# Items prepared in two groups instead of three, narrower mask products and a new order, in a decoder layer on 8 cores

## The chip, the cores and the metric

The kernel runs on 8 cores of one Trainium2 chip. Every core computes 4 of the 32 items; no core waits for another. The time is the device time of the slowest core in microseconds (us), as the median of several runs. The profile is that of one execution, on its slowest core (core 3).

## What is computed

Each item is 128 tokens of width 128, in fp32. One layer is applied, with three residual additions (cut to what matters):

```
x = x + attn(layernorm(x))            # 16 heads of 8, its own layernorm with gamma and beta inside,
                                      # causal mask: col <= row and col >= row - 32
x = x + xattn(layernorm(x), ctx, ctx) # 16 heads, keys and values are ctx itself, no mask that cuts
x = x + ffn(layernorm(x))             # gate and up (128 -> 512), relu(gate)^2 * up, down (512 -> 128);
                                      # activations rounded to 8 bits, weights to -1, 0, 1
# attn: xn = (x - mu) * rsqrt(var + eps) * gamma + beta; qkv = xn @ W_qkv.T
#       softmax(mask(q k^T / sqrt(8))) v, then @ W_out.T, + its input
```

## The kernel before

Tokens lie on the 128 partitions, one item beside the other. Three stages follow each other for each item: the masked attention (steps with s), the attention to the context (steps with c), and the feed-forward part (steps with f, h, gate, up, dn). Softmax needs each row's greatest score, so scores are computed twice: a first product with queries on the partitions, whose row maxima VectorE takes, and a second, turned one with keys on the partitions, to which TensorE adds the negated maxima and of which ScalarE takes the exponentials.

The steps of a masked attention, in the program's names and the lines of the kernel before:

- **Preparation of a group of items**: `sstats` (mean and variance, VectorE), `spow` (L463, L466: the reciprocal deviation, ScalarE), `z` (L882), `zT` (L720: TensorE turns z), `xn` (L473: ScalarE copies it out of PSUM with gamma and beta), `qp` and `k0` or `kp` (L729: queries and keys), `v` (L739), and the copies `qtake` (L479), `ktake` (L484), `vtake` (L489) on ScalarE. GpSimd computes `sbase` (the residual).
- **Keys of one head slot each**: for the groups below `EARLY` VectorE makes them out of PSUM (`sk1`, L888); for the others ScalarE copies the keys (`ktake`) and GpSimd makes them (`sk2`, L373).
- **First scores** `s1` (L592, L598, L611), their **maxima** `smax` (L896, in two halves), `snT` (L656, turned), `sntake` (L505), **second scores** `s2` (L622 mask, L628 scores), `sneg` (L667: less the maxima), `sexp` (L513: exponentials, two halves), `spv` (L690: weights times values, two halves), `stake` (L520), `sOT` (L703), `snorm` (L907, L909), `sOn`, `sonT`, `sP` (L760), `x1` (L919).

The context attention has the same steps with c (`c1` is L638, `c2` L647, `cmax` L896); its keys `ck1` (L379) and values `cv` (L384) are made by GpSimd, which also rounds the feed-forward weights (`wround`). `warm` (L712) are fillers: products of zeros that nothing reads.

The 4 items of a core are prepared in three groups, items 0, 1, and 2 with 3:

```
GROUPS = [(0, 1), (1, 2), (2, B)]
```

In `s1` the mask is put into PSUM ahead of the scores, by products of a small identity with the mask rows: for each of 4 banks one product 128 columns wide (`unit`, L592), and one that overwrites the first 32 rows (`ident_4`, L598): 8 products per item. `s2` puts its mask in with 16 products of 32x32 tiles (L622).

The order of all steps is a table written by hand, `ORDER_TEXT`: every engine runs its own steps in the table's order, and each word such as `s1.0.2@0123` names the step, its part, its item (or group) and the PSUM banks. A step waits until the banks' last readers are done. gamma and beta come by their own transfer (`affine`), issued by ScalarE; all other loads are issued by SyncE.

Of the kernel before, what the change touches and what calls it, by code (L numbers as in the profile page):

```python
# [50 lines left out]
sstats.0.0 seen.0.0@0 warm.4.0@7 spow.0.0 sbase.0.0 warm.5.0@7 seentake.0.0 z.0.0 sbase.1.0 zT.0.0@0 warm.6.0@7
sbase.2.0 xn.0.0 cfill.0.0 k0.0.0@0 qp.0.0@1 sk1.0.0 warm.7.0@7 qtake.0.0 sstats.0.1 s1.0.0@6701 sstats.0.2 spow.0.1
sbase.0.1 s2.0.0@2345 smax.0.0 spow.0.2 sbase.1.1 smax.1.0 sbase.2.1 sbase.0.2 z.0.1 snT.0.0@0 z.0.2 sntake.0.0
zT.0.1@1 xn.0.1 sneg.0.0 sbase.1.2 zT.0.2@0 sexp.0.0 wsum.0.0 qp.0.1@1 v.0.0@6 ck1.0.0 v.0.1@7 vtake.0.0 sexp.1.0
k0.0.1@2 spv.0.0@6 sbase.2.2 sk1.0.1 qtake.0.1 wcross.0.0@3 xn.0.2 ck1.1.0 spv.1.0 wmean.0.0 vtake.0.1 s1.0.1@4501
stake.0.0 ck1.2.0 s2.0.1@2367 smax.0.1 ck1.3.0 wround.0.0 smax.1.1 kp.0.2@4 wround.1.0 snT.0.1@5 qp.0.2@0 sntake.0.1
cv.0.0 ktake.0.2 sOT.0.0@1 qtake.0.2 sneg.0.1 sk2.0.2 snorm.0.0 v.0.2@4 sexp.0.1 sOn.0.0@5 sk2.0.3 sonT.0.0 sexp.1.1
s1.0.2@0123 spv.0.1@5 wround.2.0 smax.0.2 vtake.0.2 spv.1.1 wround.3.0 smax.1.2 s1.0.3@6701 stake.0.1 wround.4.0
s2.0.2@4523 smax.0.3 wround.5.0 smax.1.3 wround.6.0 sOT.0.1@6 snT.0.2@7 wround.7.0 snT.0.3@0 snorm.0.1 sP.0.0@1
sntake.0.2 sntake.0.3 x1.0.0 sneg.0.2 wround.8.0 xstats.0.0 sexp.0.2 s2.0.3@6701 xpow.0.0 sexp.1.2 xq.0.0 sneg.0.3  # L60
spv.0.2@4 sexp.0.3 spv.1.2 sOn.0.1@5 stake.0.2 cT.0.0@2 sonT.0.1 cqtake.0.0 sOT.0.2@4 sexp.1.3 sP.0.1@5 snorm.0.2
c1.0.0@6723 x1.0.1 xstats.0.1 sOn.0.2@5 spv.0.3@4 cmax.0.0 xpow.0.1 sonT.0.2 spv.1.3 sP.0.2@5 stake.0.3 cmax.1.0
c2.0.0@0167 xq.0.1 cnT.0.0@4 sOT.0.3@2 x1.0.2 cntake.0.0 cT.0.1@3 snorm.0.3 cqtake.0.1 cneg.0.0 xstats.0.2 cexp.0.0
c1.0.1@4523 xpow.0.2 cexp.1.0 sOn.0.3@0 cpv.0.0@1 cmax.0.1 sonT.0.3 cpv.1.0 cmax.1.1 c2.0.1@6745 ctake.0.0 xq.0.2
cOT.0.0@1 cnT.0.1@0 sP.0.3@2 cnorm.0.0 cntake.0.1 cT.0.2@3 x1.0.3 cneg.0.1 cqtake.0.2 x2.0.0 xstats.0.3 cexp.0.1
c1.0.2@0123 fstats.0.0 xpow.0.3 centre.0.0 cexp.1.1 cpv.0.1@6 cmax.0.2 fpow.0.0 cpv.1.1 cmax.1.2 c2.0.2@4501 ctake.0.1
xq.0.3 cnT.0.2@2 cOT.0.1@3 fmax.0.0 cntake.0.2 cT.0.3@6 fprod.0.0 cnorm.0.1 cqtake.0.3 cneg.0.2 inv.0.0 cexp.0.2
fac.0.0 c1.0.3@6723 shift.0.0 x2.0.1 cpv.0.2@4 cexp.1.2 cmax.0.3 xqT.0.0@5 xqtake.0.0 cmax.1.3 gate.0.0@5 c2.0.3@0167
relu.0.0 fstats.0.1 square.0.0 cnT.0.3@5 up.0.0@2 centre.0.1 fpow.0.1 cntake.0.3 cpv.1.2 gated.0.0 cneg.0.3 ctake.0.2
hmax.0.0 cexp.0.3 cOT.0.2@4 warm.8.0@5 hinv.0.0 yscale.0.0 cnorm.0.2 cexp.1.3 cpv.0.3@0 fmax.0.1 x2.0.2 hfac.0.0  # L70
inv.0.1 fprod.0.1 fstats.0.2 hshift.0.0 cpv.1.3 fac.0.1 centre.0.2 fmax.0.2 ctake.0.3 hT.0.0@6 shift.0.1 inv.0.2
fac.0.2 cOT.0.3@7 fpow.0.2 shift.0.2 xqT.0.1@0 cnorm.0.3 xqtake.0.1 xqT.0.2@4 htake.0.0 lx2.0.3 fprod.0.2 gate.0.1@5
centre.0.3 up.0.1@0 relu.0.1 fmax.0.3 dn.0.0@1 fstats.0.3 warm.9.0@7 xqtake.0.2 inv.0.3 square.0.1 fac.0.3 gate.0.2@4
fpow.0.3 lshift.0.3 up.0.2@5 relu.0.2 gated.0.1 xqT.0.3@6 warm.10.0@7 xqtake.0.3 fprod.0.3 square.0.2 hmax.0.1
# [979 lines left out]
```

## Time and profile before

| | us |
|---|---|
| median of 3 runs | 70.25 (70.23 to 70.27) |
| the profiled execution | 70.06 |
| its span on core 3, the slowest | 68.3 |
| spans of the other cores | 66.9 to 67.6 |
| busy: TensorE, VectorE, ScalarE, GpSimd | 57.7, 43.9, 41.3, 33.9 |

The span runs from the first to the last instruction of a core; the execution's time is 1.76 longer. Busy times of TensorE include the depth of its pipeline, so 85% busy does not mean that it is full. The masked attention fills the span from about 8 to 33 us, the context attention from 31 to 55, the feed-forward part the end.

### The profile page before, as it was taken

The page shows a single profiled execution, that of the slowest core. Times are in us where ns is not written, and L with a number is a line of the kernel's source. Part 1 is how long each engine was busy: PE and PEld are TensorE (multiplying, and loading weights), DVE is VectorE, ACT ScalarE, POOL GpSimd, SP SyncE. Part 2 cuts the span into 40 slices and gives each one's busy share as a digit, 9 for nine tenths or more (in the row PEclk, how much of TensorE's full clock was granted, in tenths as well). Part 3 has the DMA queues.
Part 4 walks back from the last instruction along what each step waited for, and adds up shares of the span by engine and source line. Part 5 has one row for each costly group of instructions (what it writes and reads, how often), then busy time and mean ns, then how long its engine had stood idle before and what let it go on. Part 6 is the DMA issues. An engine that isn't in the chain of part 4 may idle for free.

```text
span 68.3 us, 2549 instructions; the slowest of 8 cores (66.9 to 68.3 us)
## 1 busy us (share of the span) xinstructions
PE 57.7 (85%) x1026; PEld 35.1 (51%) x1026; DVE 43.9 (64%) x126; ACT 41.3 (61%) x84; POOL 33.9 (50%) x98
## 2 busy tenths in 40 slices
PE   3958999899997999989987998998798688796830
PEld 1204449666774676864673583483364453323710
DVE  5540849843730756406795788894898878999550
ACT  3946340795069402996308628538886999997820
POOL 5454188998539887400401204707213867767300
PEclk9999999999999999999999999999999999999999
DMA  0799981000000000000000000000000000000022
GB/s 0 171 127 218 248 284 37 0 0 0 10 0 5 10 0 0 10 0 5 14 0 0 0 10 0 0 0 10 0 0 0 10 0 0 0 0 0 0 77 77
DMA packets 1595, 2.25 MB, mean 33 GB/s; under 512 B 304, under 2 KB 1200, under 8 KB 1584
## 3 DMA queue, kind: packets, MB, share of 16 engines
q1 hardware_dynamic: 1440, 2.10, 12.6%
q8 instruction: 8, 0.13, 0.7%
q10 hardware_dynamic: 144, 0.00, 0.1%
q14 instruction: 3, 0.02, 0.1%
HBM read 1.84 MB, written 0.26 MB: 31 GB/s over the span
## 4 chain that ended last, share of the span: by engine, by line
PE 47%; DVE 13%; issue 12%; ACT 12%; POOL 9%; DMA 4%; ACTq 0%; POOLq 0%; DVEq 0%
PE psum L647 7%; PE psum L628 6%; DVE c_neg L896 5%; ACT s_exp L513 4%; PE psum L611 4%; PE psum L729 4%; DMA x_in<-in_x 4%; PE psum L638 3%; PE psum L690 3%; PE psum L703 3%; PE psum L667 3%; DVE h_small L986 2%; PE psum L800 2%; PE psum L622 2%; POOL f_rstd L345 2%
## 5 line engine op out<-in xcount | busy, mean ns | idle before, releaser
L896 DVE TENSOR_REDUCE c_neg<-psum 128x8 bf16<-128x1024 f32 x8 | 9.4, 1220 | 2.7 <-PE psum L638 2.7
L513 ACT ACTIVATE s_exp<-psum 128x1024 f32<-128x1024 f32 x8 | 8.1, 1032 | 0.7 <-PE psum L667 0.5
L712 PE MATMUL psum<-zeros 128*128 128x512 bf16 x19 | 7.4, 484 | 1.2 <-DVE zeros L825 1.2
L896 DVE TENSOR_REDUCE s_neg<-psum 128x8 bf16<-128x512 f32 x8 | 5.2, 686 | 5.0 <-PE psum L611 5.0
L513 ACT ACTIVATE c_exp<-psum 128x1024 f32<-128x1024 f32 x8 | 7.9, 1021 | 0.3
L505 ACT CAST s_negT<-psum 128x128 bf16<-128x128 f32 x4 | 1.0, 268 | 8.2 <-PE psum L656 8.2
L628 PE MATMUL psum<-s_q,s_k 32*128 32x128 f32 x128 | 5.5, 316 | 0.0
L690 PE MATMUL psum<-c_exp,c_v 128*32 128x128 f32 x128 | 4.9, 278 | 0.6 <-ACT c_exp L513 0.5
L638 PE MATMUL psum<-c_k,c_q 32*128 32x512 f32 x32 | 4.6, 637 | 0.9 <-ACT c_q L496 0.4
L628 PEld LDWEIGHTS psum<-s_q,s_k 32*128 32x128 f32 x128 | 4.7, 219 | 1.1 <-issue 1.1
L343 POOL TENSOR_SCALAR c_var<-c_mv 128x1 f32<-128x1 f32 x4 | 0.8, 191 | 8.9 <-DVE c_mv L868 8.9
L647 PE MATMUL psum<-c_q,c_k 32*128 32x128 f32 x128 | 4.7, 283 | 0.3 <-DVE c_neg L896 0.2
L690 PEld LDWEIGHTS psum<-c_exp,c_v 128*32 128x32 f32 x128 | 3.1, 109 | 3.4 <-ACT c_exp L513 3.0
L647 PEld LDWEIGHTS psum<-c_q,c_k 32*128 32x128 f32 x128 | 3.9, 186 | 1.2 <-DVE c_neg L896 1.0
L690 PE MATMUL psum<-s_exp,s_v 128*32 128x128 f32 x128 | 4.5, 276 | 0.0
L611 PE MATMUL psum<-s_k,s_q 32*32 32x256 f32 x128 | 4.1, 444 | 0.0
L907 DVE RECIPROCAL s_rs<-psum 128x16 f32<-128x16 f32 x4 | 1.0, 258 | 4.3 <-PE psum L703 4.3
L690 PEld LDWEIGHTS psum<-s_exp,s_v 128*32 128x32 f32 x128 | 3.2, 109 | 0.8 <-issue 0.4
L729 PE MATMUL psum<-xnT,wqk 128*128 128x128 f32 (+1 forms) x12 | 3.3, 391 | 0.3 <-ACT xnT L473 0.2
L888 DVE TENSOR_TENSOR s_k<-psum,of_slot 128x512 f32<-128x512 f32 x2 | 1.4, 692 | 3.3 <-PE psum L729 3.3
L800 PE MATMUL psum<-ident,hidden 128*128 128x128 f32 x16 | 2.5, 279 | 1.1 <-ACT hidden L557 0.9
L505 ACT CAST c_negT<-psum 128x128 bf16<-128x128 f32 x4 | 1.1, 266 | 4.0 <-PE psum L656 4.0
(146 smaller groups left out, 139.5 us busy)
## 6 DMA issues: line engine op xcount, KB each, us to landing
w<-in_w_second SPq DMA_DIRECT2D x1, 896.0 KB, 7.7
c_kT<-in_ctx_t SPq DMA_DIRECT2D x1, 256.0 KB, 7.9
c_kn<-in_ctx_k SPq DMA_DIRECT2D x1, 256.0 KB, 8.1
out<-y_out SPq DMA_DIRECT2D x4, 64.0 KB, 1.6
x_in<-in_x SPq DMA_DIRECT2D x1, 192.0 KB, 3.4
wqk<-in_w_first SPq DMA_DIRECT2D x1, 128.0 KB, 2.9
x_in<-in_x SPq DMA_DIRECT2D x1, 64.0 KB, 2.7
affine<-in_w_affine ACTq DMA_DIRECT2D x1, 1.0 KB, 2.9
```

The lines of the kernel that those rows point to most:

```text
L505: nc.scalar.copy(negT[:, g, :], bank(turned, g)[:, 0:S]).then_inc(emptied[turned], 1)
L513: nc.scalar.activation(exp[:, g % EXPS, 2 * half:2 * half + 2, :], two_banks(scores, g, half), ACT.Exp, scale=SCALE).then_inc(emptied[scor ...
L611: last = mm(bank("s1", g, i)[by_head(c, BLOCK), 0:HPC * SEEN], s_q[rows, queries], s_k1[rows, g, :, first:first + SEEN], start=False, stop ...
L628: mm(bank("s2", g, i)[:, by_head(j, S)], s_k1[rows, g, j, :], s_q[rows, token(g)], start=False, stop=False, skip_group_check=True)
L638: last = mm(bank("c1", g, i), c_q[rows, g, :], c_k1[rows, :, token(g)], start=True, stop=True, skip_group_check=True)
L647: mm(bank("c2", g, i)[:, by_head(j, S)], c_k1[rows, j, token(g)], c_q[rows, g, :], start=(j == 0), stop=False, skip_group_check=True)
L667: last = mm(bank(second, g, i)[:, by_head(j, S)], ident_4[rows, j:j + 1].to_broadcast([RG, S]), negT[rows, g, :], start=False, stop=True, ...
L690: last = mm(to[VC * two:VC * (two + 1), by_head(i, S)], v[:, g].rearrange("p h c -> p (h c)")[:, first:first + VC], exp[:, g % EXPS, 2 * i ...
L712: mm(bank("warm", i), zeros[:, 0:128], zeros[:], start=True, stop=True, skip_group_check=True)
L729: mm(bank(step, p)[:, 0:len(each_of(p)) * S], weights, xnT[:, tokens_of(p)], start=True, stop=True, skip_group_check=True).then_inc(filled ...
L800: last = tr(bank("hT", g)[:, at], hidden[:, g, at], ident[:])
L896: V.tensor_reduce(neg[:, g, 2 * half:2 * half + 2, 0:HPC], two_banks(name, g, half)[:, :, 0:HPC * width] .rearrange("p i (j k) -> p i j k" ...
```

## The change

Items are prepared in two groups: item 0, then items 1 to 3 together. Only item 0's keys are made by VectorE; those of items 1, 2 and 3 by GpSimd out of one copy of three items. `s1` puts its mask in with 16 products of 32x32 tiles. `copies` takes the place of `unit` and is now only used by the single product that spreads the mask (`seen`). gamma and beta are two more columns of the first weights, and ScalarE issues no load. The table of the order is new throughout.

```
-GROUPS = [(0, 1), (1, 2), (2, B)]
+GROUPS = [(0, 1), (1, B)]
-EARLY = 2
...
-const.0.0 warm.0.0@7 negs.0.0 const.1.0 warm.1.0@7 slots.0.0 warm.2.0@7 slots.1.0 fill.0.0 sfill.0.0 warm.3.0@7
+const.0.0 warm.0.0@7 negs.0.0 fill.0.0 warm.1.0@7 slots.0.0 warm.2.0@7 sfill.0.0 const.1.0 warm.3.0@7 sstats.0.0
...
-        affine = sb("affine", [128, 2])
-        wqk = sb("wqk", [128, 2 * D])
+        w1 = sb("w1", [128, 2 * D + 2])
+        wqk, gam, bet = w1[:, 0:2 * D], w1[:, 2 * D:2 * D + 1], w1[:, 2 * D + 1:2 * D + 2]
...
-            act.dma_start(affine[:], w_affine).then_inc(affine_in, 16)
...
                 for i in range(CH):
                     rows = row_group(i)
-                    mm(bank("s1", g, i)[:, 0:HPC * SEEN], unit[rows, :],
-                       seen[rows, BAND:BAND + SEEN].unsqueeze(1).to_broadcast([RG, HPC, SEEN]),
-                       start=True, stop=False, skip_group_check=True)
-
-                for i in range(CH):
-                    rows = row_group(i)
-                    mm(bank("s1", g, i)[0:BLOCK, 0:HPC * SEEN], ident_4[rows, :],
-                       seen[rows, BAND + BLOCK:BAND + BLOCK + SEEN].unsqueeze(1).to_broadcast([RG, HPC, SEEN]),
-                       start=True, stop=False, skip_group_check=True)
+                    for c in range(BLOCKS):
+                        first = BAND if c else BAND + BLOCK
+                        mm(bank("s1", g, i)[by_head(c, BLOCK), 0:HPC * SEEN], ident_4[rows, :],
+                           seen[rows, first:first + SEEN].unsqueeze(1).to_broadcast([RG, HPC, SEEN]),
+                           start=True, stop=False, skip_group_check=True)
                 pe.wait_ge(emptied["qp"], GROUP_OF[g] + 1)
-                if g < EARLY:
-                    pe.wait_ge(emptied["k0"], g + 1)
+                if g == 0:
+                    pe.wait_ge(emptied["k0"], 1)
                 else:
-                    pe.wait_ge(s_k_alone, g - EARLY + 1)
+                    pe.wait_ge(s_k_alone, g)
...
-                    dve.wait_ge(ident_b_set, 2)
-                    V.tensor_copy(unit[:].rearrange("p (i r) -> p i r", r=BLOCK),
-                                  ident_4[:].unsqueeze(1).to_broadcast([128, CH, BLOCK])).then_inc(ident_b_set, 1)
+                    V.tensor_copy(copies[:].rearrange("p (i r) -> p i r", r=BLOCK),
+                                  ident[:, 0:BLOCK].unsqueeze(1).to_broadcast([128, CH, BLOCK])).then_inc(ident_b_set, 1)
```

Three places of the order matter for what follows. On TensorE, from the end of item 0's second scores (L628, now L619) to item 1's first scores. Before:

```order
L628 MATMUL psum<-s_q,s_k 128x128 x16
L656 MATMUL psum<-ident_b,s_neg 128x128
L720 MATMUL psum<-ident,z 128x128
L667 MATMUL psum<-s_negT,ident 128x128 x16
L720 MATMUL psum<-ident,z 128x128 x2
L729 MATMUL psum<-xnT,wqk 128x128
L739 MATMUL psum<-w,xnT 128x128 x2
L729 MATMUL psum<-xnT,wqk 128x128
L690 MATMUL psum<-s_exp,s_v 32x128 x8
L747 MATMUL psum<-wsum,ones 128x3
L690 MATMUL psum<-s_exp,s_v 32x128 x8
L592 MATMUL psum<-seen,unit 128x256 x4
```

And now:

```order
L619 MATMUL psum<-s_q,s_k 128x128 x16
L711 MATMUL psum<-ident,z 128x128 x3
L647 MATMUL psum<-ident_b,s_neg 128x128
L730 MATMUL psum<-w,xnT 128x128
L720 MATMUL psum<-xnT,w 128x384
L658 MATMUL psum<-s_negT,ident 128x128 x16
L738 MATMUL psum<-wsum,ones 128x3
L720 MATMUL psum<-xnT,w 128x384
L730 MATMUL psum<-w,xnT 128x128 x3
L589 MATMUL psum<-seen,ident 32x256 x16
L602 MATMUL psum<-s_k,s_q 32x256 x16
L681 MATMUL psum<-s_exp,s_v 32x128 x16
```

The projections of items 1 to 3 now all stand ahead of item 1's first scores, and item 0's products with the values (L681) behind them. On ScalarE, the same stretch, before:

```order
L505 CAST s_negT<-psum 128x128
L473 ACTIVATE xnT<-psum,affine 128x128
L513 ACTIVATE s_exp<-psum 128x1024
L489 COPY s_v<-psum 128x16x8
L513 ACTIVATE s_exp<-psum 128x1024
L479 COPY s_q<-psum 128x128
```

And now:

```order
L468 ACTIVATE xnT<-psum,w 128x384
L484 COPY s_v<-psum 128x16x8
L500 CAST s_negT<-psum 128x128
L479 COPY s_k<-psum 128x384
L508 ACTIVATE s_exp<-psum 128x1024
L474 COPY s_q<-psum 128x384
L508 ACTIVATE s_exp<-psum 128x1024
```

Item 0's exponentials now stand behind the copies of three items. Last, ScalarE around the last item's exponentials of the context attention (`c_exp` x2) and the copy `ctake` behind them (`c_oT`). Before:

```order
L505 CAST c_negT<-psum 128x128
L520 COPY c_oT<-psum 128x256
L513 ACTIVATE c_exp<-psum 128x1024 x2
L557 ACTIVATE hidden<-hidden,plus_round,h_small 128x512
L520 COPY c_oT<-psum 128x256
```

And now:

```order
L500 CAST c_negT<-psum 128x128
L527 ACTIVATE xr<-xc,plus_round,f_small 128x128
L508 ACTIVATE c_exp<-psum 128x1024 x2
L552 ACTIVATE hidden<-hidden,plus_round,h_small 128x512
L534 ACTIVATE xqT<-psum,minus_round 128x128
L515 COPY c_oT<-psum 128x256
```

One copy of item 1's feed-forward part (L534, `xqtake`) now stands ahead of the last item's `ctake`, and its `shift` (L527) ahead of the exponentials.

## Rows read from the trace of the kernel before

**Rows 1.** Spans and granted clock of the cores, slowest and fastest.

```profile
core 3: 68.3 us, clock 1.000
core 6: 66.9 us, clock 1.000
```

**Rows 2.** TensorE, single lines: name, ns min/median/max, first and last start.

```profile
L712 PE MATMUL psum<-zeros x19: 378/379/634, 1.2 to 62.6; 128*128 128x512 bf16 x19
...
L628 PE MATMUL psum<-s_q,s_k x12: 273/380/416, 11.3 to 11.7; 32*128 32x128 f32 x12
```

**Rows 3.** Chain that ended last, 5 to 17 us: start, us, what.

```profile
7.82 0.40 PE psum L592 x4
8.21 0.33 PE psum L598 x4
...
10.13 1.88 PE psum L628 x32
12.01 0.18 PE psum L656
...
12.53 0.43 PE psum L667 x16
...
14.55 0.57 PE psum L690 x16
15.13 0.31 PE psum L747 x2
15.44 0.57 PE psum L690 x16
16.02 0.22 PE psum L592 x4
16.24 0.22 PE psum L598 x4
```

**Rows 4.** The same chain, 18 to 25 us.

```profile
18.50 0.63 PE psum L729 x2
...
19.19 0.49 PE psum L729 x2
...
20.23 0.64 PE psum L739 x4
...
20.98 0.42 issue
...
24.96 1.10 PE psum L628 x32
```

**Rows 5.** Timeline: start, us, engine, line, operation, forms, count.

```profile
5.63 0.46 ACT L473 ACTIVATE xnT<-psum,affine 128x128 f32<-128x128 f32 x1 [0.84 <-PE psum L720]
5.99 0.72 ACT L451 CAST c_v<-zeros 128x612 f32<-128x612 bf16 x1
...
12.99 1.03 ACT L513 ACTIVATE s_exp<-psum 128x1024 f32<-128x1024 f32 x1
...
15.12 0.60 ACT L473 ACTIVATE xnT<-psum,affine 128x256 f32<-128x256 f32 x1
...
19.39 0.38 ACT L484 COPY s_k<-psum 128x256 f32<-128x256 f32 x1
...
19.91 2.04 POOL L373 TENSOR_TENSOR s_k<-s_k,of_slot 128x512 f32<-128x512 f32 x2 [1.95 <-ACT s_k L484]
```

**Rows 6.** Timeline of TensorE: 16 mask products of 32x32 tiles, and their weight loads.

```profile
24.11 0.55 PEld L622 LDWEIGHTS psum<-seen,ident 32*32 32x32 bf16 x16
...
27.35 0.44 PE L622 MATMUL psum<-seen,ident 32*32 32x512 bf16 x16
```

**Rows 7.** Page, costliest groups: ScalarE's copies of the turned maxima, and what they waited for.

```profile
L505 ACT CAST s_negT<-psum 128x128 bf16<-128x128 f32 x4 | 1.0, 268 | 8.2 <-PE psum L656 8.2
```

**Rows 8.** Timeline, the end: ScalarE and VectorE around the last item.

```profile
56.15 0.37 ACT L539 ACTIVATE xqT<-psum,minus_round 128x128 bf16<-128x128 f32 x1
...
58.40 0.69 DVE L981 TENSOR_TENSOR hidden<-hidden,psum 128x512 f32<-128x512 f32 x1
```

More of the change, by code:

```diff
@@ L49 @@
 ORDER_TEXT = """
-const.0.0 warm.0.0@7 negs.0.0 const.1.0 warm.1.0@7 slots.0.0 warm.2.0@7 slots.1.0 fill.0.0 sfill.0.0 warm.3.0@7
[L51 to L74, printed above, removed]
@@ new lines @@
+warm.4.0@7 slots.1.0 spow.0.0 sbase.0.0 warm.5.0@7 cfill.0.0 z.0.0 sbase.1.0 seen.0.0@0 zT.0.0@1 seentake.0.0
+sbase.2.0 warm.6.0@7 xn.0.0 k0.0.0@1 qp.0.0@0 sk1.0.0 warm.7.0@7 qtake.0.0 sstats.0.1 s1.0.0@6701 spow.0.1 sbase.0.1
+s2.0.0@2345 smax.0.0 z.0.1 sbase.1.1 smax.1.0 zT.0.1@6 sbase.2.1 snT.0.0@7 xn.0.1 v.0.0@0 wsum.0.0 vtake.0.0 kp.0.1@6
+sntake.0.0 ck1.0.0 cv.0.0 sneg.0.0 ktake.0.1 wcross.0.0@7 sexp.0.0 sk2.0.1 qp.0.1@0 wmean.0.0 v.0.1@1 qtake.0.1
+ck1.1.0 sexp.1.0 s1.0.1@2367 sk2.0.2 vtake.0.1 spv.0.0@0 smax.0.1 ck1.2.0 spv.1.0 sk2.0.3 smax.1.1 s1.0.2@4523
@@ new lines @@
+stake.0.0 s2.0.1@0167 wround.0.0 smax.0.2 wround.1.0 smax.1.2 ck1.3.0 snT.0.1@4 sOT.0.0@5 sntake.0.1 snT.0.2@2
+snorm.0.0 sntake.0.2 wround.2.0 sneg.0.1 sexp.0.1 s2.0.2@2345 wround.3.0 wround.4.0 sexp.1.1 sOn.0.0@0 wround.5.0
+sneg.0.2 spv.0.1@1 sexp.0.2 wround.6.0 spv.1.1 sonT.0.0 wround.7.0 stake.0.1 s1.0.3@6723 sexp.1.2 wround.8.0 sOT.0.1@1
+sP.0.0@0 smax.0.3 spv.0.2@4 snorm.0.1 spv.1.2 x1.0.0 sOn.0.1@5 xstats.0.0 stake.0.2 s2.0.3@6701 sonT.0.1 smax.1.3
+xpow.0.0 xq.0.0 sOT.0.2@2 snT.0.3@3 sP.0.1@5 snorm.0.2 sntake.0.3 cT.0.0@4 x1.0.1 sneg.0.3 cqtake.0.0 xstats.0.1
@@ new lines @@
+sexp.0.3 c1.0.0@2345 xpow.0.1 sexp.1.3 sOn.0.2@6 cmax.0.0 spv.0.3@7 sonT.0.2 spv.1.3 cmax.1.0 c2.0.0@0123 stake.0.3
+xq.0.1 sOT.0.3@7 cnT.0.0@6 sP.0.2@4 snorm.0.3 cntake.0.0 cT.0.1@5 x1.0.2 cneg.0.0 cqtake.0.1 xstats.0.2 cexp.0.0
+c1.0.1@6745 xpow.0.2 cexp.1.0 sOn.0.3@0 cmax.0.1 cpv.0.0@1 sonT.0.3 cpv.1.0 cmax.1.1 c2.0.1@2367 ctake.0.0 xq.0.2
+cOT.0.0@1 cnT.0.1@0 cT.0.2@4 cnorm.0.0 sP.0.3@5 cntake.0.1 cqtake.0.2 x1.0.3 cneg.0.1 x2.0.0 xstats.0.3 cexp.0.1
+c1.0.2@0145 fstats.0.0 xpow.0.3 centre.0.0 cexp.1.1 cpv.0.1@2 cmax.0.2 fpow.0.0 cpv.1.1 fmax.0.0 cmax.1.2 c2.0.2@6701
@@ new lines @@
+fprod.0.0 ctake.0.1 inv.0.0 xq.0.3 cnT.0.2@4 cOT.0.1@5 fac.0.0 cntake.0.2 cT.0.3@2 cnorm.0.1 shift.0.0 cneg.0.2
+cqtake.0.3 cexp.0.2 x2.0.1 c1.0.3@4523 fstats.0.1 cexp.1.2 centre.0.1 fpow.0.1 xqT.0.0@6 cpv.0.2@7 cmax.0.3 xqtake.0.0
+cpv.1.2 cmax.1.3 gate.0.0@6 ctake.0.2 c2.0.3@0145 relu.0.0 square.0.0 fmax.0.1 cnT.0.3@2 cOT.0.2@3 inv.0.1 fprod.0.1
+cntake.0.3 fac.0.1 up.0.0@6 cnorm.0.2 shift.0.1 cneg.0.3 gated.0.0 cexp.0.3 xqT.0.1@3 warm.8.0@7 warm.9.0@7 hmax.0.0
+x2.0.2 cexp.1.3 cpv.0.3@2 hinv.0.0 yscale.0.0 hfac.0.0 fstats.0.2 hshift.0.0 cpv.1.3 centre.0.2 fpow.0.2 fmax.0.2
@@ new lines @@
+xqtake.0.1 inv.0.2 hT.0.0@4 ctake.0.3 fac.0.2 fprod.0.2 shift.0.2 cOT.0.3@5 gate.0.1@2 htake.0.0 cnorm.0.3 xqT.0.2@3
+up.0.1@0 relu.0.1 lx2.0.3 dn.0.0@1 xqtake.0.2 centre.0.3 square.0.1 fmax.0.3 gate.0.2@3 fstats.0.3 up.0.2@2 relu.0.2
+warm.10.0@7 inv.0.3 fpow.0.3 fac.0.3 warm.11.0@7 lshift.0.3 square.0.2 gated.0.1 xqT.0.3@3 fprod.0.3 warm.12.0@7
+xqtake.0.3 hmax.0.1 gate.0.3@3 up.0.3@0 gated.0.2 relu.0.3 warm.13.0@7 warm.14.0@7 hinv.0.1 warm.15.0@7 yscale.0.1
+hmax.0.2 square.0.3 warm.16.0@7 warm.17.0@7 hfac.0.1 warm.18.0@7 yscale.0.2 hinv.0.2 gated.0.3 hshift.0.1 hfac.0.2
@@ L154, in is_free @@
                 if was == "kp":
-                    eng.wait_ge(emptied["kp"], item - EARLY + 1)
+                    eng.wait_ge(emptied["kp"], item)
                 else:
@@ L166, in build @@
         ident_4 = sb("ident_4", [128, BLOCK], BF16)
-        unit = sb("unit", [128, CH * BLOCK], BF16)
+        copies = sb("copies", [128, CH * BLOCK], BF16)
         seen_1 = sb("seen_1", [128, BAND + S], BF16)
@@ L581, in copy_seen @@
                 pe.wait_ge(masks_set, MASKS)
-                mm(bank("seen", 0)[:, 0:BAND + S], unit[0:BLOCK, :],
+                mm(bank("seen", 0)[:, 0:BAND + S], copies[0:BLOCK, :],
                    seen_1[0:BLOCK, :], start=True, stop=True).then_inc(filled["seen"], 1)
```

29 lines of the change are left out of this document (13 added, 16 removed).

## The prediction

> **What bounds the kernel now.** I read the list of the cores first: core 3 ends last, 1.4 us behind the fastest [rows 1]. Its profiled execution took 70.06 us, 0.19 under the median of 70.25; the sum below is made against 70.06, and its difference is taken over to the median. Next I read the chain that ended last. From 6 to 27 us nearly all of it is TensorE: its own work, one step behind the other, with single pieces of waiting such as the 0.42 us at 20.98 [rows 3, 4]. ScalarE stands idle there: its four copies of the turned maxima alone waited 8.2 us for TensorE [rows 7]. So in the masked attention a piece of TensorE's work taken away is time, and work that moves to ScalarE or GpSimd costs nothing until it is late. At the end VectorE works without a gap from 58.40 on [rows 8]: there the last item's start decides.
>
> One more thing has to be seen. The granted clock reads 1.00 on every core [rows 1], yet equal work takes twice as long early as late: a filler lasts up to 634 ns, the usual one 379 [rows 2]; the 32 passes of item 0's second scores take 1.88 us of the chain, item 2's 1.10 [rows 3, 4]. Single passes of that line go from 416 to 273 ns within the starts of 11.3 to 11.7 us [rows 2]. So core 3 works at the lower level, 1.2 GHz, until about 11.4 us and at the upper one behind that, though TensorE has been given fillers since 1.2 us.
>
> **The change, part by part.**
>
> *Start, until item 0's second scores.* No load, no step on item 0's path is added; what moves are the second filling on ScalarE (0.72 us, before at 5.99) and the copy of the mask behind it. They now stand ahead of `xn`. Before `xn` ScalarE stood idle for 0.84 us [rows 5]: room for the filling, hardly for the small one of 36 columns that comes with it. I take 0; bounds 0 and, if the whole filling came on top, +0.7. The transfer of gamma and beta that falls away and the two extra columns of the first weights lie beside other loads; first weights are needed only by the projections at 6.2: 0. Item 0's own mask falls from two blocks, 0.40 and 0.33, to one [rows 3]: 0.33 less at the lower level. The clock's rise need not come sooner, so behind it only half of that is left: second scores end at 11.87 instead of 12.01.
>
> *Preparation.* This is the part with a new wait. From 11.87 on: three transposes, some 0.5 to their end, 12.4. `xn` took 0.46 for one item and 0.60 for two [rows 5], so 0.74 for three: 13.15. `kp` for three items: two items took 0.49 in the stream and 0.63 behind other work [rows 4]; half as much again of the first, and 0.14 for the start, is 0.88: from 13.2 to 14.1. `ktake` took 0.38 for two, so about 0.47: 14.55. Only then item 0's exponentials begin, 1.55 later than the 12.99 of before [rows 5]. Queued behind `ktake` on GpSimd is `sk2` of item 1, 1.02 us (2.04 for two) [rows 5]: 15.6. TensorE meanwhile does `sneg` 0.43, `wcross` 0.31, `qp` 0.74 (1.5 times 0.49) and `v` 0.96 (1.5 times 0.64) [rows 3, 4]: 16.5. So the keys and exponentials lie under the projections, and item 1's first mask starts at 16.5 instead of 16.02. TensorE then still owes item 0's products with the values, 0.57 and 0.57 [rows 3], but no longer owes `kp`, `qp` and `v` of the last group, 0.63, 0.49 and 0.64 [rows 4]. Together 0.48 + 1.14 − 1.76 = **−0.14**, the start's gain included. Bounds: −0.6 (a pass of three costs little more than one of two) and +0.9 (ScalarE's 1.55 of delay less what its larger copies save: `xn` 0.46 and 0.60 become 0.74, the query and value copies save some 0.3 together).
>
> *Masks of items 1 to 3.* Two blocks of 0.22 each [rows 3] become one. The nearest row is the 16-product mask of the second scores: 16 products of 512 columns took 0.44 us from first start to last end [rows 6], little more than the length of one, so 16 tiles do run side by side. I take one block of 0.22 and save 0.22, three times: **−0.66**. The lower bound is that. The upper one is from the weight loads: behind other work 16 loads took 0.55 us [rows 6]; if the first scores had to wait for them, each item would lose 0.33 over the 0.22 taken, 0.11 more than before, or +0.33.
>
> A rule speaks against this part: the Trainium skill (TensorEngine Tiling (Array Packing), Instruction Overhead) gives each matmul about 60 cycles of overhead however few columns it has. By it, as an estimate, 8 products more would cost 8 x 25 ns = 0.2 us per item and the masks would save nothing. The row of 16 products in 0.44 us speaks against that reading for tiles that do not overlap.
>
> *Waits between 16 and 34 us.* By the new table's banks I find three: item 2's second scores for `snorm` of item 0, item 2's products with the values for its exponentials' second half, and the first `c1` for `x1`; some 0.3 each. Before there are three of the same size, the 0.42 at 20.98 [rows 4] the largest. Taken as equal; bounds ±0.5.
>
> *The end.* The last item's `ctake` now waits for one copy of item 1 more, 0.37 [rows 8], and `shift` of that item stands ahead of the exponentials; VectorE's unbroken work from 58.40 on moves with the last item. Some of it is covered by the exponentials: **+0.30**, between 0 and 0.6.
>
> Sum: −0.14 − 0.66 + 0.30 = **−0.50**: 69.56 against 70.06, and 69.75 against the median of 70.25.
>
> **The rivals.**
>
> 1. *ScalarE becomes the bound* (slower). Item 0's exponentials start 1.55 later, and items 1 to 3 wait for keys that go from TensorE over ScalarE to GpSimd. If the exponentials, not the projections, end last, the +0.9 from above takes the place of −0.14, and faster masks only lengthen a wait: 70.25 + 0.9 + 0.3 = 71.4; with half of that 70.8. It decides as soon as item 1's first scores start later than 17.0, 0.5 beyond my 16.5. For it: the chain `xn`, `kp`, `ktake`, exponentials is new and has no slack of its own. Against it: the 8.2 us that ScalarE waited [rows 7].
> 2. *The narrow products cost more than the wide ones* (slower): with +0.33 for the masks the sum is −0.14 + 0.33 + 0.30, or 70.75. It decides when a mask block of items 1 to 3 takes over 0.6 us. For it the loads' 0.55, against it the 0.44 of the products [rows 6].
> 3. *No change*: TensorE's saving turns into waits for VectorE's maxima and the end takes back the rest: 70.25.
> 4. *The clock rises sooner.* The first six fillers now follow one another without the mask product between them. If core 3 were at the upper level throughout item 0's scores, 1.88 would be 1.10 and the masks 0.22 [rows 3, 4]; core 6, which ends 1.4 earlier [rows 1], is then the mark: 69.75 − 1.4 = 68.35. Against it: before, TensorE was fed from 1.2 us on as well, and fillers still took 634 ns [rows 2].
>
> **How the numbers follow.** A measurement of this kernel can tell 0.2%, 0.14 us, from no change. My forecast: 0.62, with 69.1 to 70.1 as its own range. Rival 1: 0.14; rival 2: 0.10; rival 3: 0.09; rival 4: 0.05. The range is 68.9 to 70.9: it holds the forecast, rival 3, rival 2 and the nearer half of rival 1. Faster: the forecast and rival 4, less the forecast's slow edge, 0.65; slower: both rivals and a part of that edge, 0.25; the same: 0.10.
>
> **What would show it.** Right: a mask block of the first scores of about 0.2 to 0.3 us; item 1's first mask at 16.2 to 16.8 on a core whose clock rises at 11.4; the first `c2` about 0.8 us sooner than before, and the last `ctake` only some 0.5 sooner. Wrong: ScalarE without idle time between 14.5 and 27 us and TensorE waiting for exponentials there (rival 1), or mask blocks above 0.5 (rival 2).

## The result and the profile after

| | before | after |
|---|---|---|
| median, 4 runs each (us) | 70.26 (70.23 to 70.42) | 68.18 (67.47 to 68.71) |
| the profiled execution | 70.06 | 67.47 |
| its span on core 3, the slowest in both | 68.3 | 65.7 |
| spans of the other cores | 66.9 to 67.6 | 64.4 to 65.6 |

The ratio is 0.962, interval 0.9577 to 0.9662: faster by 3.8%. Runs more than 1.5% above the fastest of their kernel, or with one die at a lower clock, are left out of the ratios, though the medians hold them: two of the four after (68.6, 68.71), and below four of twelve with six fillers, four of six with wide masks (69.17 to 70.75) and one of twelve with groups and order alone (71.96). The predicted 69.75 had the direction; its range ended at 68.9, 0.7 above the time.

The two profiled executions, cut on core 3 at points that both have (starts of instructions, us):

| stretch, up to | before | after | its length moved by | predicted |
|---|---|---|---|---|
| item 0's z turned (L720, now L711) | 5.09 | 4.47 | −0.62 | 0 |
| item 0's first mask | 7.82 | 7.20 | 0 | 0 |
| item 1's first mask | 15.95 | 14.76 | −0.57 | +0.48 |
| item 0's queries for the context turned (L766, now L757) | 30.22 | 28.49 | −0.54 | −0.62 −0.66 |
| first exponentials of the context | 36.51 | 34.30 | −0.48 | 0 |
| the last item's exponentials | 52.20 | 49.78 | −0.21 | 0 |
| its `ctake` | 54.90 | 52.56 | +0.08 | +0.30 |
| its last product with the gate (L981, now L971) | 61.45 | 58.82 | −0.29 | 0 |
| the last output | 65.96 | 63.33 | 0 | 0 |
| sum | | | −2.63 | −0.50 |

So the gain is not where the prediction put it: 0.62 lies ahead of TensorE's first real work, and 0.9 behind the turning of item 0's queries. The start in the chain that ended last, core 3, before and after (start, us, what):

```profile
0.73 2.67 DMA x_in<-in_x
...
5.09 0.46 PE psum L720
```

```profile
0.73 2.05 DMA x_in<-in_x
...
2.80 0.30 DVE s_bn L864
...
4.47 0.46 PE psum L711
...
7.20 0.44 PE psum L589 x10
...
8.90 0.69 DVE s_neg L886
9.59 0.78 DVE z L872 x3
...
10.51 0.53 PE psum L711 x3
```

The chain begins with item 0's input. It landed 2.1 us after its issue, before 2.7. The list of the loads in the first 7 us of core 3 shows it, first before (name, queue, KB, us to landing; above them a queue's packets, MB, share), then after:

```profile
q10 hardware_dynamic: 144, 0.00, 1.1%
...
x_in<-in_x SPq DMA_DIRECT2D x1, 64.0 KB, 2.7
affine<-in_w_affine ACTq DMA_DIRECT2D x1, 1.0 KB, 2.9
```

```profile
x_in<-in_x SPq DMA_DIRECT2D x1, 64.0 KB, 2.1
```

The load of gamma and beta is 1 KB, but a queue of its own moved 144 packets beside the input. Over the cores the input took 2.1 to 2.7 us before and 1.8 to 2.1 after.

Then the clock. TensorE of core 2 and of core 3 after, the same program (start, us, engine, line, operation, forms, count, [idle before <- releaser]), and last core 3 before:

```profile
4.43 0.38 PE L703 MATMUL psum<-zeros 128*128 128x512 bf16 x1
5.25 0.68 PE L720 MATMUL psum<-xnT,w 128*128 128x128 f32 x4 [0.44 <-ACT xnT L468]
...
7.81 1.17 PE L619 MATMUL psum<-s_q,s_k 32*128 32x128 f32 x32
```

```profile
4.71 0.63 PE L703 MATMUL psum<-zeros 128*128 128x512 bf16 x1
5.58 1.19 PE L720 MATMUL psum<-xnT,w 128*128 128x128 f32 x4 [0.23 <-ACT xnT L468]
...
9.03 1.17 PE L619 MATMUL psum<-s_q,s_k 32*128 32x128 f32 x32
```

```profile
10.06 1.95 PE L628 MATMUL psum<-s_q,s_k 32*128 32x128 f32 x32
```

The same filler takes 0.38 on core 2 and 0.63 on core 3, the same four projections 0.68 and 1.19: core 2 was at the upper of the clock's two levels by 4.4 us, core 3 only when its second scores began, and still 2 us sooner than before [rows 2]. Below, a core "rises" when its products go from the longer to the shorter times. Cores 0 to 2, 4, 5 and 7 rose ahead of item 0's first scores, 3 and 6 behind them; before, none rose ahead of them.

The prepared group, core 3 after, first a row of TensorE's timeline and then the chain:

```profile
10.51 0.52 PE L711 MATMUL psum<-ident,z 128*128 128x128 f32 x3 [0.30 <-DVE z L872]
```

```profile
12.76 0.34 PE psum L658 x16
...
14.16 0.67 PE psum L730 x6
14.83 0.26 PE psum L589 x16
15.09 0.70 PE psum L602 x25
```

The order is as forecast: `xn`, keys, queries and values follow, item 1's mask comes behind them without a wait for ScalarE, and the mask's block is 0.26 where two of 0.22 stood [rows 3]. One wait is new: TensorE's second scores end at 10.20, and the three transposes wait 0.30 for VectorE's `z`, which stands behind half of the maxima.

The end, ScalarE and then VectorE of core 3 after, in the timeline:

```profile
52.31 0.37 ACT L534 ACTIVATE xqT<-psum,minus_round 128x128 bf16<-128x128 f32 x1
52.56 0.38 ACT L515 COPY c_oT<-psum 128x256 f32<-128x256 f32 x1
```

```profile
55.99 0.68 DVE L971 TENSOR_TENSOR hidden<-hidden,psum 128x512 f32<-128x512 f32 x1
...
57.31 0.68 DVE L971 TENSOR_TENSOR hidden<-hidden,psum 128x512 f32<-128x512 f32 x1
57.90 0.16 DVE L981 RECIPROCAL h_small<-h_small 128x1 f32<-128x1 f32 x1
...
58.82 0.69 DVE L971 TENSOR_TENSOR hidden<-hidden,psum 128x512 f32<-128x512 f32 x1
```

What TensorE hands to `ctake`, in its own rows after:

```profile
51.77 0.64 PE L681 MATMUL psum<-c_exp,c_v 128*32 128x128 f32 x16 [0.18 <-ACT c_exp L508]
```

These products with the values end at 52.41. `ctake` could not start before that, so of the 0.25 from `xqtake`'s start to `ctake`'s at most 0.15 is a delay. VectorE before, behind the row at 58.40 [rows 8]:

```profile
59.84 0.17 DVE L991 RECIPROCAL h_small<-h_small 128x1 f32<-128x1 f32 x1
59.92 0.69 DVE L981 TENSOR_TENSOR hidden<-hidden,psum 128x512 f32<-128x512 f32 x1
...
61.45 0.69 DVE L981 TENSOR_TENSOR hidden<-hidden,psum 128x512 f32<-128x512 f32 x1
```

VectorE's reciprocal (57.90 after) now stands behind the gate product of item 2 (57.31) and not ahead of it as before; the spacing of these products is 1.32 and 1.51, before it was 1.52 and 1.53.

### The profile page after: what moved, and what is told of

It reads as the page before. It is cut to its first block, busy times and chain, and to the rows that moved or that the text cites. A ratio compares the mean times of both kernels' runs of the same rounds, so it can differ in the third digit from the quotient of the medians.

```text
span 65.7 us, 2593 instructions; the slowest of 8 cores (64.4 to 65.7 us)
## 1 busy us (share of the span) xinstructions
PE 55.7 (85%) x1054; PEld 34.0 (52%) x1054; DVE 44.0 (67%) x125; ACT 40.7 (62%) x79; POOL 34.2 (52%) x96
## 2 busy tenths in 40 slices
DMA packets 1451, 2.25 MB, mean 34 GB/s; under 512 B 160, under 2 KB 1056, under 8 KB 1440
## 4 chain that ended last, share of the span: by engine, by line
PE 51%; DVE 22%; ACT 10%; issue 9%; DMA 3%; DVEq 0%; ACTq 0%
DVE c_neg L886 7%; PE psum L629 7%; PE psum L638 5%; PE psum L619 5%; PE psum L602 5%; PE psum L681 5%; PE psum L720 4%; PE psum L694 4%; ACT hidden L552 4%; DMA x_in<-in_x 3%; PE psum L791 3%; DVE hidden L971 2%; PE psum L589 2%; ACT xnT L468 2%; DVE z L872 2%
## 5 line engine op out<-in xcount | busy, mean ns | idle before, releaser
L703 PE MATMUL psum<-zeros 128*128 128x512 bf16 x19 | 7.0, 485 | 1.2 <-DVE zeros L816 1.2
L681 PE MATMUL psum<-c_exp,c_v 128*32 128x128 f32 x128 | 4.8, 277 | 0.5 <-ACT c_exp L508 0.5
L619 PE MATMUL psum<-s_q,s_k 32*128 32x128 f32 x128 | 4.7, 283 | 0.0
L619 PEld LDWEIGHTS psum<-s_q,s_k 32*128 32x128 f32 x128 | 3.9, 186 | 1.0 <-issue 1.0
L681 PEld LDWEIGHTS psum<-c_exp,c_v 128*32 128x32 f32 x128 | 3.0, 109 | 2.7 <-ACT c_exp L508 1.5
L681 PE MATMUL psum<-s_exp,s_v 128*32 128x128 f32 x128 | 4.4, 276 | 0.0
L703 PEld LDWEIGHTS psum<-zeros 128*128 128x128 bf16 x19 | 2.2, 121 | 3.1 <-DVE zeros L816 1.2
L681 PEld LDWEIGHTS psum<-s_exp,s_v 128*32 128x32 f32 x128 | 3.2, 109 | 0.9 <-issue 0.4
L422 POOL TENSOR_TENSOR x<-c_o,x 128x128 f32<-128x128 f32 x3 | 1.4, 455 | 4.3 <-DVE c_o L899 4.2
L369 POOL TENSOR_TENSOR s_k<-s_k,of_slot 128x512 f32<-128x512 f32 x3 | 3.1, 1041 | 0.5 <-ACT s_k L479 0.5
L515 ACT COPY s_oT<-psum 128x256 f32<-128x256 f32 x4 | 1.5, 377 | 3.0 <-PE psum L681 3.0
```

Of the source, the lines that this page charges most:

```text
L369: G.tensor_tensor(s_k1[:, g], s_k[:, token(g)].unsqueeze(1).to_broadcast([128, HPC, S]), of_slot[:].unsqueeze(2).to_broadcast([128, HPC, S ...
L619: mm(bank("s2", g, i)[:, by_head(j, S)], s_k1[rows, g, j, :], s_q[rows, token(g)], start=False, stop=False, skip_group_check=True)
L681: last = mm(to[VC * two:VC * (two + 1), by_head(i, S)], v[:, g].rearrange("p h c -> p (h c)")[:, first:first + VC], exp[:, g % EXPS, 2 * i ...
L703: mm(bank("warm", i), zeros[:, 0:128], zeros[:], start=True, stop=True, skip_group_check=True)
```

## The experiments

Theory A at first: the gain comes from the sooner input, the clock's sooner rise and the masks. Rival: one of these alone carries it, or groups and order do. From the second set on (the run of the changed kernel again), A stands as revised there: groups, order, masks and the sooner input bring the gain, and the clock's rise does not set the slowest core. Where an edit is cut, three dots stand. All kernels ran beside the kernel before on one chip per set; its medians there were 70.07, 70.06, 70.08 and 70.00.

**One load alone** (kernel before):

```
...
-            act.dma_start(affine[:], w_affine).then_inc(affine_in, 16)
...
+        w1 = sb("w1", [128, 2 * D + 2])
+        wqk, gam, bet = w1[:, 0:2 * D], w1[:, 2 * D:2 * D + 1], w1[:, 2 * D + 1:2 * D + 2]
...
```

> The kernel before, with gamma and beta as two more columns of the first weights and no load from ScalarE; nothing else. Theory A (the changed kernel gained at its start: item 0's input lands sooner without the third small load, and TensorE's clock rises sooner): the first transpose starts at 4.3 to 4.5 us on every core instead of 4.5 to 5.15; the time falls by 0.3 to 0.6, to 69.7 to 69.95, since the clock still rises late. Theory B (the gain is that of masks, groups and order, and the early input was that one execution's): 70.25, within 0.15.

69.63, ratio 0.9945 (0.9905 to 0.9986): some 0.4. The input landed by 2.2 us on five of the eight cores, on three at 2.3 to 2.7, and the first transposes started at 4.24 to 5.08, not all by 4.5: late landings become rarer, they don't end.

**Six fillers in a row alone** (kernel before; the mask's spreading stands behind them):

```
-sstats.0.0 seen.0.0@0 warm.4.0@7 spow.0.0 sbase.0.0 warm.5.0@7 seentake.0.0 ...
+sstats.0.0 warm.4.0@7 spow.0.0 sbase.0.0 warm.5.0@7 seen.0.0@0 seentake.0.0 ...
```

> The kernel before, with its first six fillers in a row and the product that spreads the mask behind them; nothing else. Theory A: the clock rises before or within item 0's scores on most cores; on the slowest core the 32 passes of item 0's second scores take 1.17 instead of up to 1.95 us; 69.0 to 69.5. Theory A2 (the clock rises sooner because of the earlier input and the narrow masks, not the fillers): 70.25. Theory B: 70.25, within 0.15.

70.04, ratio 1.000 (0.9952 to 1.0048). Cores 2, 3, 6 and 7 rose early and spanned 65.9 to 66.3; cores 0, 1, 4 and 5 did not and spanned 67.1 to 67.4. A core gains 1.2 by the early rise, the time nothing: it is the slowest core's.

**Four fillers ahead of the mask** (changed kernel):

```
- ... warm.3.0@7 sstats.0.0 warm.4.0@7 slots.1.0 spow.0.0 sbase.0.0 warm.5.0@7 cfill.0.0 z.0.0 sbase.1.0 seen.0.0@0 zT.0.0@1 ...
+ ... warm.3.0@7 slots.1.0 seen.0.0@0 sstats.0.0 warm.4.0@7 spow.0.0 sbase.0.0 warm.5.0@7 cfill.0.0 z.0.0 sbase.1.0 zT.0.0@1 ...
```

> The changed kernel with four fillers, the product that spreads the mask, and two fillers, as before (the identity copies it needs are made ahead of the first statistics, as before). Theory A: the late rise of the clock is back, with 1.7 to 1.95 us for item 0's second scores on the slowest core: 68.5 to 69.0 against 67.6 to 67.8 for the changed kernel. Theories A2 and B: the time of the changed kernel, within 0.2.

67.92, ratio 0.9705 (0.9651 to 0.9759). All eight cores rose late, and the time hardly moved, where A forecast 68.5 to 69.0. That the clock's rise carries the gain fell with these two.

**Two loads** (changed kernel with ScalarE's load again):

```
...
+            act.dma_start(affine[:], w_affine).then_inc(affine_in, 16)
...
```

> The changed kernel with gamma and beta loaded by ScalarE on their own, as before. Theory A: item 0's input lands up to 0.7 us later and unevenly between the cores; 68.0 to 68.4. Theory B: the time of the changed kernel, 67.6 to 67.8.

68.41, ratio 0.9771 (0.9712 to 0.983); the input took 1.9 to 2.7 us again.

**The changed kernel once more**, as a reference on the chip of the next three:

> The changed kernel once more, beside the three kernels that each undo one part of it, so that they are compared on one chip. Theory A (groups, order, masks and the sooner input bring the gain; the clock's rise does not set the slowest core): about 67.7, within 0.3 of the 67.92 of the four fillers. Rival B (the six fillers bring about 1 us by a sooner rise of the clock): 67.0, 0.9 below the kernel with four fillers.

67.78, ratio 0.9697 (0.965 to 0.9744). Theory A as revised: 0.14 below the four fillers, not 0.9. By the ratios the two loads are 0.5 slower than it. The gain here is 3.0%, some 2.1 us, and so it is in the runs of `ctake` first and of the small load behind the first weights below; the 3.8% above rest on two runs, one of them the profiled one. Cores 2 and 3 rose late again; core 3:

```profile
9.03 1.78 PE L619 MATMUL psum<-s_q,s_k 32*128 32x128 f32 x32
```

**Wide masks** (changed kernel; the 8 products of before):

```
-                    for c in range(BLOCKS):
-                        first = BAND if c else BAND + BLOCK
-                        mm(bank("s1", g, i)[by_head(c, BLOCK), 0:HPC * SEEN], ident_4[rows, :],
+                    mm(bank("s1", g, i)[:, 0:HPC * SEEN], unit[rows, :],
...
```

> The changed kernel with the 8 wide products for the mask of the first scores in place of the 16 narrow ones. Theory A (each item's mask is one block shorter, 0.16 us as the trace of the changed kernel reads, and item 0's one block at the lower clock, 0.33): 0.5 to 0.8 above the changed kernel on the same chip, so 68.3 to 68.5. Rival C (the masks lie beside other waits and bring nothing): no difference. Rival D (narrow products cost more): 0.3 below the changed kernel.

68.11 and 68.18, ratio 0.9739 (0.9667 to 0.9811): 0.3 to 0.4 more, below A's 0.5 to 0.8, and the interval holds rival C as well; the median of all six runs, 69.26, lies above A. So the time does not size the masks here; the trace does. The stretch from item 1's first mask to the turned queries is 14.13 to 14.15 on its eight cores, 13.69 to 13.73 on those of the changed kernel once more: some 0.4 for three items. From item 0's mask to its second scores, at the lower level, it is 2.25 on core 0, and 1.95 on core 3 of the changed kernel once more: 0.30. TensorE of core 0 with wide masks:

```profile
15.00 0.29 PE L587 MATMUL psum<-seen,unit 32*128 32x256 bf16 x4
...
15.26 0.89 PE L606 MATMUL psum<-s_k,s_q 32*32 32x256 f32 x32
```

and of core 3 after:

```profile
14.76 0.33 PE L589 MATMUL psum<-seen,ident 32*32 32x256 bf16 x16
14.89 0.90 PE L602 MATMUL psum<-s_k,s_q 32*32 32x256 f32 x32
```

The scores begin 0.26 behind the first wide product and 0.13 behind the first narrow one: the second block overlapped the scores, so 0.13 an item was to be had there, not 0.22, which for three items makes 0.39.

**Narrow masks alone** (kernel before):

```
-                    mm(bank("s1", g, i)[:, 0:HPC * SEEN], unit[rows, :],
+                    for c in range(BLOCKS):
+                        first = BAND if c else BAND + BLOCK
+                        mm(bank("s1", g, i)[by_head(c, BLOCK), 0:HPC * SEEN], ident_4[rows, :],
...
```

> The kernel before with the 16 narrow mask products alone. Theory A: 0.5 to 0.8 less than the kernel before, so about 69.4 against 70.05. Rival C: 70.05, no difference. Rival D: 70.4.

69.20, ratio 0.9889 (0.9836 to 0.9942): 0.86 less (0.78 by the ratio), at the upper end of A. Rivals C and D fall.

**Groups and order alone** (changed kernel; the edits of two loads, four fillers and wide masks together, so that against the kernel before there remain the groups with their waits, and the table of the order:)

```
-GROUPS = [(0, 1), (1, 2), (2, B)]
+GROUPS = [(0, 1), (1, B)]
...
```

> Two groups and the new order alone: gamma and beta in their own load, four fillers ahead of the mask product as before, the 8 wide products. By the terms of the prediction, -0.14 for the preparation (0.17 of it the start's) and +0.30 for the end: 70.2 to 70.35. Theory A (the traces: preparation and end each some 0.3 to 0.6 better than predicted; undoing load and masks costs 0.5 and 0.6): 69.0 to 69.3. Rival E (the groups alone bring nearly all of the 2.1): 68.2 or less.

69.48, ratio 0.9913 (0.9874 to 0.9952): 0.58 less, between the prediction's terms (+0.15 to +0.3) and A (−0.75 to −1.05). Rival E falls.

**Everything but groups and order** (kernel before with the edits of one load, six fillers and narrow masks together; against the changed kernel there remain the groups with their waits, and the table:)

```
-GROUPS = [(0, 1), (1, B)]
+GROUPS = [(0, 1), (1, 2), (2, B)]
...
```

> The kernel before with one load, six fillers and the 16 narrow products, but its three groups and its order. If the parts add up as measured one by one (load 0.4, fillers 0, masks 0.75): 68.9 to 69.1. If groups and order are what makes the other parts count: 69.5 or more.

69.03, ratio 0.9894 (0.9831 to 0.9956): 1.05 less (0.74 by the ratio), as forecast for parts that add up: load and masks brought 0.44 and 0.86 alone. Groups and order bring 0.58 alone and some 1.3 on top of the rest; why they bring more there is not shown.

**The back half's order alone** (kernel before; its own table up to the first context scores, the new table behind them):

```
 ... wround.8.0 xstats.0.0 sexp.0.2 s2.0.3@6701 xpow.0.0 ... sonT.0.1 sOT.0.2@4 sexp.1.3 sP.0.1@5 snorm.0.2
-c1.0.0@6723 x1.0.1 xstats.0.1 sOn.0.2@5 spv.0.3@4 cmax.0.0
+x1.0.1 xstats.0.1 c1.0.0@2345 xpow.0.1 sOn.0.2@6 cmax.0.0
```

> The kernel before with its own table up to the first context scores and the new kernel's order and banks behind them; groups, masks and loads as before. By the prediction's term for the end, the last item's copy behind one of item 1: +0.30, 70.35. Theory A, read from the traces (first context scores to first exponentials 0.48 sooner, exponentials of all items 0.21, end 0.2 to 0.3): 0.6 to 0.9 less than the kernel before, 69.1 to 69.5. Rival G (this gain hangs on the state that the three-item group leaves behind, not on the order): 70.05, no difference.

70.95, ratio 1.0132 (1.0059 to 1.0204): slower by 0.9. A missed, and so did rival G. On its core 3 the turned queries are followed by the first exponentials after 7.45 (29.43 to 36.88), before 6.29; from there on it goes as after: 15.46 to the last exponentials, 2.79 to `ctake`, 6.26 to the last gate product. The chain of its slowest core, 1, at the junction:

```profile
31.83 0.29 DVE x L919
...
32.47 1.18 PE psum L638 x8
...
33.69 0.46 issue
34.15 1.24 DVE c_neg L896
```

The first context scores wait for item 1's residual (L919), which reads a PSUM bank that they take in the new order. On VectorE it stands behind the normalization of item 2, and that behind two exponentials: on core 3 it begins 1.44 behind the turned queries here, 0.37 after.

**The back half's order put back** (changed kernel, from the first context scores on the table of before):

> The changed kernel up to its first context scores, then the order and banks of the kernel before. Theory K (the 0.48 between first context scores and first exponentials comes from the front: with three items prepared together items 1 and 2 are further on when the context stage begins; only the last 0.42 come from the order behind): 0.4 above the changed kernel, about 68.2. Theory A as it stood (all of it lies in the order behind): 0.9 above, 68.7.

69.09, ratio 0.988 (0.9836 to 0.9925): 1.3 above the changed kernel, more than either theory said. On core 3: 6.68 from the turned queries (28.92) to the first exponentials (35.60), after 5.81; then 15.59, 2.71 and 6.54, nearly the numbers of before (15.69, 2.70, 6.55). Its chain:

```profile
29.61 1.03 ACT s_exp L508
...
30.69 1.14 PE psum L629 x8
```

With the old order the context's first scores stand behind an exponential, whose banks they take. So the two things are told apart: about 0.4 (−0.23, +0.09, −0.29) belongs to the order of the back half, whatever is ahead of it. At the junction either mixture meets a wait that neither of its parents has, and is worse than both, by 1.16 and 0.39 against before.

The 0.48 itself has three parts. From the turned queries to the first context scores it is 1.05 before and 0.86 after, from there to VectorE's maxima 1.71 and 1.26, from the maxima to the exponentials 3.53 and 3.69. The second, in the chain of core 3 before and after:

```profile
32.30 0.18 DVE c_mv L868
32.51 0.47 issue
32.98 1.24 DVE c_neg L896
```

```profile
29.35 1.17 PE psum L629 x8
30.52 0.03 issue
...
30.61 1.24 DVE c_neg L886
```

The first scores of before start at 31.27 and end at 32.41, VectorE is free at 32.48, and it starts only at 32.98. This stretch is 1.68 to 1.71 on every core of the six kernels with three groups that have a trace here, and 1.26 to 1.28 on every core of the eleven with two, with either order of the back half. So 0.4 goes with the groups and the order ahead of the junction alone; what holds VectorE there stays open.

**`ctake` first** (changed kernel):

```
-xqtake.0.1 inv.0.2 hT.0.0@4 ctake.0.3 fac.0.2 ...
+inv.0.2 hT.0.0@4 ctake.0.3 xqtake.0.1 fac.0.2 ...
```

> The changed kernel with the last item's copy (ctake) put ahead of item 1's copy (xqtake) on ScalarE again, as before. By the prediction's term: 0.25 to 0.37 less, about 67.5. Theory A (the copy waits for the products with the values, which end 0.15 before it): 0.1 less at most, 67.7 to 67.8.

67.82, ratio 0.9705 (0.9649 to 0.976), the changed kernel's 0.9697: nothing. The term of +0.30 falls, A holds. In its profiled execution, 67.63, no core rose ahead of item 0's first scores, though its first six fillers stand in a row as well: one more sign that the early rise does not carry the time.

**The small load behind the first weights** (changed kernel):

```
...
-            sp.dma_start(w1[:], w_first).then_inc(w1_in, 16)
+            sp.dma_start(wqk[:], w_first).then_inc(wqk_in, 16)
+            sp.dma_start(affine[:], w_affine).then_inc(affine_in, 16)
...
```

> The changed kernel with gamma and beta in a load of their own, issued by SyncE behind the first weights instead of by ScalarE beside the input. Theory F (the small load of 128 rows of 8 bytes only harms where it runs beside the input of item 0): the input lands as in the changed kernel, 1.9 to 2.2 us, and the time is within 0.2 of it, 67.8 to 68.0. Rival H (any further load costs, wherever it is issued): 68.3 to 68.5, as with the load issued by ScalarE.

67.80, ratio 0.9695 (0.964 to 0.9751): theory F. The loads of its core 3:

```profile
x_in<-in_x SPq DMA_DIRECT2D x1, 64.0 KB, 1.9
affine<-in_w_affine SPq DMA_DIRECT2D x1, 1.0 KB, 3.2
```

On all cores the input took 1.9 to 2.0 us. So not the number of loads counts, but that this one ran beside the input; whether its issue by a second engine, in a queue of its own, matters too is not told apart, since the run changes both. One execution of each kernel here has a trace: in the six kernels with ScalarE's load the input took 2.6 us or more on 12 of 48 cores, in the ten with one load on 1 of 80; the means are 2.26 and 2.06.

**Seven fillers in a row** (changed kernel; the turning of z directly behind them, then the mask's spreading into a bank of its own):

```
- ... warm.5.0@7 cfill.0.0 z.0.0 sbase.1.0 seen.0.0@0 zT.0.0@1 seentake.0.0 sbase.2.0 warm.6.0@7 xn.0.0 k0.0.0@1 ...
+ ... warm.5.0@7 warm.6.0@7 cfill.0.0 z.0.0 sbase.1.0 zT.0.0@1 seen.0.0@5 sbase.2.0 xn.0.0 seentake.0.0 k0.0.0@1 ...
```

> The changed kernel with seven fillers in a row, the turning of z directly behind them and the product that spreads the mask behind that. If a row of fillers without a break is what lets the clock rise early, the slowest core's second scores of item 0 take 1.2 in place of 1.8 and begin near 8.0 instead of 9.0: 0.7 to 1.2 less, 66.6 to 67.1. If when a core's clock rises does not hang on the fillers' row alone: some cores stay late and the time stays within 0.2 of the changed kernel, 67.6 to 68.0.

67.91, ratio 0.9728 (0.967 to 0.9786). Cores 0, 1, 4, 6 and 7 had second scores by 7.9 to 8.3, cores 2, 3 and 5 only at 9.0 to 9.5; the spans are 64.5 to 64.9 and 65.7 to 66.0. More fillers don't take the slowest core along.

**No fillers at the start** (changed kernel without the first six):

```
-const.0.0 warm.0.0@7 negs.0.0 fill.0.0 warm.1.0@7 slots.0.0 warm.2.0@7 sfill.0.0 const.1.0 warm.3.0@7 sstats.0.0
...
+const.0.0 negs.0.0 fill.0.0 slots.0.0 sfill.0.0 const.1.0 sstats.0.0
...
```

> The changed kernel without the six fillers at the start. If they bring the clock's rise forward on the slowest core too: all cores at double durations until about 14 us or later, 1.5 or more above the changed kernel. If the slowest core's rise comes from the work behind them: within 0.4, 67.7 to 68.2.

68.14, ratio 0.9731 (0.9681 to 0.9781). TensorE of its core 4, the slowest:

```profile
5.92 1.19 PE L720 MATMUL psum<-xnT,w 128*128 128x128 f32 x4 [0.23 <-ACT xnT L468]
...
9.49 2.09 PE L619 MATMUL psum<-s_q,s_k 32*128 32x128 f32 x32
```

All eight cores begin their second scores at 8.9 to 9.5, yet all are at the upper level behind 12 us. The slowest core is 0.6 longer in span than with seven fillers, and the time 0.23. A row of fillers makes an early rise likelier and no more: by item 0's four projections (0.68 and not 1.19) had risen 30 of 72 cores in the nine traces with six in a row, from none to six of eight, 8 of 48 with four, 5 of 8 with seven, none without.

## Why the prediction was wrong

**The start, taken as 0 up to TensorE's first real work, was −0.62.** The step that failed is "The transfer of gamma and beta that falls away [...] lie beside other loads", put at 0. It lay beside the one load that the chain begins with. Removing it is worth 0.44 in the kernel before and, put back into the changed one, it costs 0.5; the 0.62 on core 3 holds a part of chance, since one core of the repeated run after had the input at 2.5. The rows ahead of the prediction begin the chain at 5 us; the first 3 us do not appear in its argument.

**Item 0 until item 1's mask, taken as +0.48, was −0.57.** From the end of the second scores to item 1's mask 4.63 were forecast, and 4.56 (10.20 to 14.76) came, but partly by luck: a wait of 0.30 for VectorE's `z` that the prediction does not have, and values that took 0.67 and not 0.96 cancel. What was missed most is the clock: 32 second scores in 1.17 instead of 1.95 [rows 3 has its 1.88 on the chain]. That is rival 4, at a chance of 0.05; the reason against it (fillers at 634 ns although TensorE was fed from 1.2 us) said nothing of six in a row. But rival 4 would have been wrong too, and its 68.35 is near the time by luck: in the traces with four, six, seven and no fillers the slowest core is one that rose late, and the times, 67.78 to 68.18, stay within 0.4. Core 3 of the repeated run after has second scores of 1.78 and no wait for `z`; there the two stretches from item 0's first mask to the turned queries took 21.68, before 22.40. Against the forecast −0.80 for both, that is −0.72, with 0.17 of it the clock's; but this too is the sum of two errors, −0.18 for +0.48 and −0.54 for −1.28. Of the second, the masks were −0.41 and the work no longer owed −0.13 in place of −0.62, since two steps that stood behind the turned queries (L703 and L760 from 30.71 to 31.27 before) now stand ahead of them.

**The masks, taken as −0.66, were −0.41** for items 1 to 3, some 0.3 for item 0 at the lower clock. The direction and the absence of a price for 16 products were right: rival 2 fell. The size was off because the two wide blocks were read as 0.44 in a row on the chain, while the scores already started 0.26 after the first. The Trainium skill (TensorEngine Tiling (Array Packing), Instruction Overhead) gives each matmul about 60 cycles of overhead. By the prediction's estimate from it the saving should have been none; the 0.13 from first narrow product to first score speaks against adding it up for tiles that do not overlap.

**The context stage, taken as unchanged up to the end, was −0.69.** The step "Waits between 16 and 34 us [...] Taken as equal" counted waits, and three against three looked the same; the −0.48 at the junction lies just inside its bounds of ±0.5. It did not ask what stood behind the last of them: before, the chain goes from 28.22 through two exponentials, the copies, the normalization and the residual of item 1 to the maxima at 32.98; after, it stays on TensorE until 28.33. Shown is that about 0.4 of the 0.48 at the junction is a wait of VectorE that goes with the groups and the order ahead of it, that the mixtures lose it again to waits of their own, and that 0.2 of the exponentials' spacing is the back half's order. Why the maxima of before start 0.57 behind the end of their scores (31.27 + 1.14), after 0.12, stays open.

**The end, taken as +0.30, was −0.21** (+0.08 and −0.29). ScalarE's order was read, and not that `ctake` waits for TensorE there; "some of it is covered by the exponentials" should have been worked out from the end of the value products. VectorE's rows, which decide the end, were not compared in the new order, where the reciprocal had moved; that it is the reciprocal which brings the 0.2 is read from the rows and not tested alone.

Rival 1 did not come on core 3: ScalarE's exponentials of item 0 start at 13.17, 0.18 later than before and not 1.55, and of the masks only item 3's waits for one, 0.2.

## What to carry to other kernels

Follow the chain to its first row, and ask of any removed load what ran beside it when it was in flight, however small it is: 1 KB in 8-byte rows cost about as much here as the narrow masks of three items saved. In a kernel timed by its slowest core, ask of each gain on which cores it falls: a clock that rises early on half of them moves the mean and not the time. A moved copy costs only what is left of it after the wait it hides under; and an order and the grouping it was written for are best changed together, since half of the new order behind the old grouping was slower than neither.
